# Query and key parts through DRAM in large pieces, high parts first, and an opening in two halves of the sequence

### Which function is being tuned?

```python
# B, T, D = 4, 512, 256; H, KV, DH = 16, 4, 16
q = (x @ Wq).reshape(B, T, H, 2 * DH).transpose(0, 2, 1, 3)
k = (x @ Wk).reshape(B, T, KV, 2 * DH).transpose(0, 2, 1, 3)
v = (x @ Wv).reshape(B, T, KV, 2 * DH).transpose(0, 2, 1, 3)
q1, q2 = rope(q[..., :DH]), rope(q[..., DH:])
k1, k2 = rope(k[..., :DH]), rope(k[..., DH:])          # each repeated for its 4 query heads
a1 = softmax(q1 @ k1.T / 4 + causal);  a2 = softmax(q2 @ k2.T / 4 + causal)
out = (a1 - lam * a2) @ v
out = normalise(out over time and channels of a head) * gn_w + gn_b
x = layernorm(x + 0.8 * out @ Wo)
x = layernorm(x + moe(x))
```

### Which lines change?

The parts in DRAM are laid out by part and query tile, so that what one stack row takes of a query tile is one contiguous run of 8 KB; slots that hold the same part are loaded by one DMA that repeats its source. The SBUF tile of the parts is split into `q_mine` and `k_mine`. SyncE's queue stores and loads the parts, the high ones before the others are made. In the opening VectorE does all the rotations and splits, in two halves of the sequence, and the projections of the second sequence stand between the banks of the first. During the first sequence GpSimd prepares the second from ahead of step 0 on (`PREP_FROM` is -4 there, 5 later); the one-time bias product moves to step 20, and the loads of `wo`, of the shared expert and the zero fill behind the opening's. The core of the diff:

```diff
-HEAD = [("v", 0, 0), ("banks", (0, 0, 8), 0), ("mt", 0, 0), ("banks", (1, 0, 16), 0), ("mt", 1, 0)]
+HEAD = [("v", 0, 0), ("prep", 0, 0), ("prep", 1, 0), ("banks", (0, 0, 8), 0), ("mt", 0, 0)]
+for _k in range(6):
+    HEAD += [("banks", (1, 16 * _k // 6, 16 * (_k + 1) // 6), 0), ("prep", 2 + _k, 0)]
+HEAD.append(("mt", 1, 0))
...
-PREP_FROM = 5
+QGROUPS = ((0, 3, 0), (3, 5, 1), (5, 6, 2))
+PREP_FROM = (-4, 5, 5)
...
+START = [(what, pair, 0) for what, pair in (
+    ("cos", 0), ("sin", 0), ("even", 0), ("odd", 0), ("cos", 1), ("sin", 1), ("even", 1), ("odd", 1), ("rest", 0),
+    ("cos", 2), ("sin", 2), ("even", 2), ("odd", 2), ("rest", 1), ("low", 0), ("rest", 2), ("low", 1))]
+START += [("cos", 0, 1), ("sin", 0, 1), ("low", 2, 0)]
...
+START_CASTS = [(part, pair, half) for half in range(2) for part, pair in ((0, 0), (0, 1), (1, 0), (0, 2), (1, 1), (1, 2))]
...
-    q_parts = nc.dram_tensor("q_parts", (B, 2, DH // 2, 2, 16, 3, QT, P), BF16, kind="Internal").ap()
-    k_parts = nc.dram_tensor("k_parts", (B, 2, P, 3, QT, P), BF16, kind="Internal").ap()
+    q_parts = nc.dram_tensor("q_parts", (B, 3, QT, 2, DH // 2, 16, 2, P), BF16, kind="Internal").ap()
+    k_parts = nc.dram_tensor("k_parts", (B, 3, 2, DH // 2, 16, QT, P), BF16, kind="Internal").ap()
...
-        NCONST = 13
+        NCONST = 10
...
+        def store_q(engine, nb, first, end, qs, written):
+            for h in range(2):
+                if qs == ALL:
+                    engine.dma_start(q_parts[nb, first:end, :, h].rearrange("s q j r a t -> (j r) (s q) (a t)"),
+                                     q_mine[:, h, first:end].rearrange("p s q a t -> p (s q) (a t)")).then_inc(written, 16)
+                    continue
+                for s in range(first, end):
+                    engine.dma_start(q_parts[nb, s, qs, h].rearrange("q j r a t -> (j r) q (a t)"),
+                                     q_mine[:, h, s, qs].rearrange("p q a t -> p q (a t)")).then_inc(written, 16)
...
-                for s in slots:
-                    sp.dma_start(q_stack[s * DH:(s + 1) * DH, qt],
-                                 q_parts[b, :, :, :, :, QPART[s], qt].rearrange("h j a r t -> (h j) (a r) t")
-                                 ).then_inc(q_loaded[qt], 16)
...
+            def load_q(b, qt, parts=(0, 1, 2)):
+                for lo, hi, part in QGROUPS:
+                    if part in parts:
+                        n = hi - lo
+                        sp.dma_start(q_stack[lo * DH:hi * DH, qt],
+                                     q_parts[b, part, qt].rearrange("h j r a t -> (h j) (r a t)").unsqueeze(0).to_broadcast([n, DH, HS * P])
+                                     ).then_inc(q_loaded[qt], 16)
+
+            def load_k(b, parts, qs, loaded):
+                for s in range(SLOTS):
+                    if KPART[s] in parts:
+                        sp.dma_start(k_stack[s * DH:(s + 1) * DH, b % 2, :, qs],
+                                     k_parts[b, KPART[s], :, :, 0:2 * KV, qs].rearrange("h j r q t -> (h j) r (q t)")).then_inc(loaded, 16)
...
+            def move_parts(b):
+                nb = b + 1
+                sp.wait_ge(high_done, b * 3 + 2)
+                store_q(sp, nb, 0, 1, ALL, high_written)
+                sp.wait_ge(high_done, b * 3 + 3)
+                store_k(sp, nb, 0, 1, ALL, high_written)
...
+                load_k(nb, (0,), ALL, k_loaded)
+                sp.wait_ge(st_full, st_at(b, LAST_ST[0], 1))
+                load_q(nb, 0, (0,))
+                sp.wait_ge(prep_done, b * NPREP + PREP_DONE[("low", 1)])
+                store_q(sp, nb, 1, 3, ALL, rest_written)
+                sp.wait_ge(prep_done, b * NPREP + PREP_DONE[("low", 2)])
+                store_k(sp, nb, 1, 3, ALL, rest_written)
+                sp.wait_ge(st_full, st_at(b, LAST_ST[1], 1))
+                load_q(nb, 1, (0,))
+                sp.wait_ge(rest_written, nb * REST_WRITES * 16)
+                load_k(nb, (1, 2), ALL, k_loaded)
+                load_q(nb, 0, (1, 2))
+                load_q(nb, 1, (1, 2))
...
                 max_rows(b, 2, turned_maxima(b, 2, 0))
-                if not prep:
+                if prep:
+                    move_parts(b)
+                else:
                     load_experts(0, 2)
                 max_rows(b, 3, turned_maxima(b, 3, 0))
...
+            qs = HALVES[0]
+            sp.wait_ge(start_high, start_cast(0, 1, 0))
+            store_q(sp, 0, 0, 1, qs, start_high_written[0])
+            sp.wait_ge(start_high, start_cast(0, 2, 0))
+            store_k(sp, 0, 0, 1, qs, start_high_written[0])
+            sp.wait_ge(start_high_written[0], HIGH_WRITES * 16)
+            load_k(0, (0,), qs, near_loaded)
+            load_q(0, 0, (0,))
+            sp.wait_ge(start_dve, START_DONE[("low", 1, 0)])
+            store_q(sp, 0, 1, 3, qs, start_rest_written[0])
+            sp.wait_ge(start_dve, START_DONE[("low", 2, 0)])
+            store_k(sp, 0, 1, 3, qs, start_rest_written[0])
+            sp.wait_ge(start_rest_written[0], START_REST * 16)
+            load_k(0, (1, 2), qs, near_loaded)
+            load_q(0, 0, (1, 2))
+            load_q(0, 1)
             max_rows(0, 0, near_count(HEAD[:HEAD.index(("mt", 0, 0)) + 1]))
+            sp.wait_ge(start_high_written[1], HIGH_WRITES * 16)
+            sp.wait_ge(start_rest_written[1], START_REST * 16)
+            load_k(0, (0, 1, 2), HALVES[1], k_loaded)
+            load_q(0, 2)
+            load_q(0, 3)
             max_rows(0, 1, near_count(HEAD))
+            load_rest()
             body(0, True, False)
...
-            c.link(nc.vector.memset(k_stack[KROWS:P], 1.0))
...
+            nc.gpsimd.memset(k_stack[KROWS:P], 1.0).then_inc(ones_ready, 1)
```

More of the change, by code:

```diff
@@ L163 @@
 MISC_TASKS = ("v", "mt", "norm", "mean", "var", "turn", "project", "tail_project", "retake", "logits",
-              "shared_gate", "shared_up", "shared_down")
+              "shared_gate", "shared_up", "shared_down", "bias")
 def tasks_at(n, ahead, post):
-    return [t for t in TASKS[n] if t[2] == 0 or (t[2] < 0 and ahead) or (t[2] > 0 and post and (ahead or t[:2] not in SHARED))]
+    return [t for t in TASKS[n] if (t[2] == 0 and not (t[0] == "bias" and post)) or (t[2] < 0 and ahead)
+            or (t[2] > 0 and post and (ahead or t[:2] not in SHARED))]
 def body_tasks(ahead, post):
@@ L259, in build @@
         raw = early.take(3 * 2 * T).rearrange("p (a h t) -> p a h t", a=3, h=2)
-        parts = early.take(3 * 3 * T, BF16).rearrange("p (a h s q t) -> p a h s q t", a=3, h=2, s=3, q=QT)
+        q_mine = early.take(2 * 3 * T, BF16).rearrange("p (h s q a t) -> p h s q a t", h=2, s=3, q=QT, a=2)
+        k_mine = early.take(3 * T, BF16).rearrange("p (s h q t) -> p s h q t", h=2, s=3, q=QT)
         q_stack = early.take(QT * HS * P // 2, BF16).rearrange("p (q r t) -> p q r t", q=QT, r=HS)
@@ L395, in build @@
         xres_loaded = sem("xres_loaded")
-        parts_written = sem("parts_written")
-        start_written = sem("start_written")
+        high_written = sem("high_written")
+        rest_written = sem("rest_written")
+        start_high_written = [sem(f"start_high_written{i}") for i in range(2)]
+        start_rest_written = [sem(f"start_rest_written{i}") for i in range(2)]
+        rope_loaded = sem("rope_loaded")
+        wo_loaded = sem("wo_loaded")
+        near_loaded = sem("near_loaded")
+        ones_ready = sem("ones_ready")
         q_loaded = [sem(f"q_loaded{i}") for i in range(QT)]
@@ L485, in build, with raw_q, part_of @@
         block = ctx.enter_context(nc.Block())
-        NCONST = 13
[L489 to L495, removed]
+        NCONST = 10
+        def raw_q(pair, qs):
+            return raw[:, pair].rearrange("p h (q t) -> p h q t", q=QT)[:, :, qs]
+        def part_of(pair, s, qs):
+            return k_mine[:, s, :, qs] if pair == 2 else q_mine[:, :, s, qs, pair]
@@ L496, in prepare @@
+        def prepare(eng, what, pair, rotated, qs):
+            ts = slice(qs.start * P, qs.stop * P)
+            X = raw[:, pair, :, ts]
+            both = [P, 2, ts.stop - ts.start]
             if what == "cos":
[L497 removed]
+                return eng.tensor_tensor(rotated[:, 0, :, ts], X, cos[:, ts].unsqueeze(1).to_broadcast(both), ALU.mult)
             if what == "sin":
[L499 removed]
+                return eng.tensor_tensor(rotated[:, 1, :, ts], X, sin[:, ts].unsqueeze(1).to_broadcast(both), ALU.mult)
@@ L500, in prepare @@
             if what == "even":
-                return eng.tensor_tensor(X[:, 0], rotated[:, 0, 0], rotated[:, 1, 1], ALU.subtract)
+                return eng.tensor_tensor(X[:, 0], rotated[:, 0, 0, ts], rotated[:, 1, 1, ts], ALU.subtract)
             if what == "odd":
-                return eng.tensor_tensor(X[:, 1], rotated[:, 1, 0], rotated[:, 0, 1], ALU.add)
+                return eng.tensor_tensor(X[:, 1], rotated[:, 1, 0, ts], rotated[:, 0, 1, ts], ALU.add)
             if what == "rest":
```

(175 more changed lines are left out.)

57 lines of the change are left out of this document (25 added, 32 removed).

### What did one profiled run look like?

One profiled execution on the slowest core, in us unless ns is written; L12 is line 12 of the kernel. 1 busy time (PEld: TensorE's weight loads), 2 busy tenths in 40 slices (PEclk: granted clock), 3 DMA queues, 4 the chain that ended last, 5 costly groups with the idle time before them and its releaser, 6 DMA issues.

```text
span 962.0 us, 10541 instructions
## 1 busy us (share of the span) xinstructions
PE 775.6 (81%) x3572; PEld 381.8 (40%) x3573; DVE 467.9 (49%) x957; ACT 340.1 (35%) x619; POOL 272.4 (28%) x220
## 2 busy tenths in 40 slices
PE   6147989489978959997894999799997759999970
PEld 3133323244333434443342435344246335555540
DVE  5542687185486537517681764775243501111115
ACT  2201546134535513325452233455641202222213
POOL 3200485001268300104961010212111372111114
PEclk9665989799997979998797999899999879999995
DMA  8596003945001491030039903030572132111105
GB/s 288 146 96 82 1 2 99 102 33 60 19 2 33 104 95 47 1 33 1 2 99 78 79 24 34 1 133 2 174 254 75 49 56 39 44 44 41 41 30 172
DMA packets 93148, 65.32 MB, mean 68 GB/s; under 512 B 59296, under 2 KB 85936, under 8 KB 93072
## 3 DMA queue, kind: packets, MB, share of 16 engines
q1 hardware_dynamic: 87456, 50.97, 32.8%
q10 hardware_dynamic: 3264, 8.65, 2.8%
q0 software_dynamic: 2384, 5.12, 1.5%
HBM read 43.22 MB, written 21.52 MB: 67 GB/s over the span
## 4 chain that ended last, share of the span: by engine, by line
PE 58%; DVE 17%; DMA 8%; SPq 6%; POOL 5%; issue 4%; ACT 2%; ACTq 0%; DVEq 0%; POOLq 0%
PE pv_ps L903 13%; PE wide_ps L998 9%; DVE mneg L1344 6%; PE wide_ps L889 6%; PE s_ps L769 5%; SPq L605 4%; PE pv_ps L1017 4%; PE wide_ps L756 4%; DMA w_exp<-q_parts 3%; PE wide_ps L873 3%; PE wide_ps L858 2%; PE s_ps L770 2%; PE misc L838 2%; POOL sorted_rows L1303 2%; DVE work L1372 2%
## 5 line engine op out<-in xcount | busy, mean ns | idle before, releaser
L1344 DVE TENSOR_REDUCE mneg<-s_ps 128x1 f32<-128x384 f32 (+3 forms) x352 | 215.8, 638 | 188.8 <-PE s_ps L770 184.8
L769 PE MATMUL s_ps<-w_exp 96*128 96x256 bf16 (+3 forms) x512 | 147.2, 328 | 99.1 <-DMA w_exp<-q_parts 67.5
L1131 ACT ACTIVATE w_exp<-wide_ps 128x512 f32<-128x512 f32 x320 | 179.4, 599 | 110.0 <-PE wide_ps L889 108.7
L1273 POOL TENSOR_SCALAR_AFFINE_SELECT w_exp<-w_exp 128x1024 f32<-128x1024 f32 x64 | 70.7, 1107 | 398.2 <-ACT w_exp L1131 398.2
L903 PE MATMUL pv_ps<-w_exp,work 128*64 128x512 f32 x640 | 182.5, 650 | 1.1 <-ACT work L1152 1.0
L889 PE MATMUL wide_ps<-w_exp 98*128 98x512 bf16 x320 | 124.0, 397 | 10.3 <-ACT w_exp L1131 6.6
L769 PEld LDWEIGHTS s_ps<-w_exp 96*128 96x128 bf16 x512 | 53.4, 105 | 147.9 <-DMA w_exp<-q_parts 69.4
L770 PE MATMUL s_ps<-mask,identb 128*128 128x128 bf16 x512 | 107.7, 237 | 0.0
L889 PEld LDWEIGHTS wide_ps<-w_exp 98*128 98x128 bf16 x320 | 31.9, 103 | 151.9 <-ACT w_exp L1131 85.5
L998 PE MATMUL wide_ps<-w_exp,tables 128*128 x184 | 87.7, 621 | 2.4 <-ACT tables L1193 0.5
L1152 ACT COPY work<-pv_ps 128x512 f32<-128x512 f32 x64 | 37.5, 585 | 98.9 <-PE pv_ps L903 98.0
(11 more groups left out here) (172 smaller groups left out, 920.5 us busy)
## 6 DMA issues: line engine op xcount, KB each, us to landing
w_exp<-q_parts SPq DMA_DIRECT2D x96, 128.0 KB, 8.9
w_exp<-w_up_in SPq DMA_DIRECT2D x8, 1024.0 KB, 8.3
q_parts<-w_exp ACTq DMA_DIRECT2D x12, 384.0 KB
work<-x_in SPq DMA_DIRECT2D x8, 512.0 KB, 4.1
w_exp<-w_down_in SPq DMA_DIRECT2D x8, 512.0 KB, 9.2
w_exp<-k_parts SPq DMA_DIRECT2D x24, 128.0 KB, 4.4
sorted_rows<-y SPq DMA_DIRECT2D x1, 2944.0 KB, 13.7
tables<-sorted_rows SPq DMA_DIRECT2D x23, 128.0 KB, 2.0
```

The source lines that it names most:

```text
L769: nc.tensor.matmul(o, q_stack[0:KROWS, qt, hs, :], keys[0:KROWS, gs, 0:qt + 1, :], start=True, stop=False)
L1131: nc.scalar.activation(probs[:, n % NP, s], st_bank(v), ACT.Exp, scale=float(DH) ** -0.5).then_inc(st_done, 1)
L1273: nc.gpsimd.affine_select(out=e, in_=e, compare_op=ALU.is_ge, fill=0.0, base=0, pattern=[[0, 8], [1, P]], channel_multiplier=-1).then_inc( ...
L1344: nc.vector.tensor_reduce(out=mneg[:, qt, rows[0]:rows[-1] + 1], in_=s_ps[:, (v - 1) % 2, 0:len(rows) * w].rearrange("p (r k) -> p r k", r ...
```

### How long did it take before?

| | |
|---|---|
| time, median of 3 | 962.69 us (961.79 to 971.33) |
| profiled execution | 963.81 us, span 962.0 us |
| busy: PE, DVE, ACT, POOL | 81%, 49%, 35%, 28% |
| DMA | 93148 packets, 65.32 MB; 59296 under 512 B |
| q1, the hardware queues' direct DMAs | 87456 packets, 50.97 MB, 32.8% of 16 engines |
| loads of the query stack (L605) | 96 of 128 KB, median 8.9 us from issue to landing |
| loads of the key stack (L614) | 24 of 128 KB, median 4.4 us |
| chain that ended last | PE 58%, DVE 17%, DMA 8%, SyncE's queue 6%, POOL 5% |

### What was expected?

TensorE waits bound the kernel, for query parts and the second sequence's input in the opening and for query stacks at three later boundaries; 962.7 - 31 (opening) - 31 (boundaries) - 3 (clock) gives about 898 us, range 882 to 916.

### Faster or slower?

Run time went up by 0.68%.

| | before | after |
|---|---|---|
| time, median of 32 runs each | 963.0 us | 969.98 us |
| ratio, with its 95% interval | | 1.0068 (1.0054 to 1.0083) |
| profiled execution; its span | 963.81; 962.0 us | 969.13; 967.2 us |
| q1: packets, share of 16 engines | 87456, 32.8% | 50912, 20.7% |
| TensorE waits for query parts, 0 to 700 us | 67.5 us | 31.1 us |

What follows compares the result with a forecast made beforehand.

Steps and rivals of the forecast that it cites:

- With 3 loads for 6, in 8 KB runs, issued well before they are used, nearly all should go: Query stack loads at sequence boundaries: nearly all of 36.5 us of TensorE waits in four waits should go; 31 us counted.
- The other side: Strongest rival: stores on SyncE's queue delay maxima rows and tile 3 loads, each sequence gains a longer wait; 985 us, 0.02.
- The opening, 31 us forecast: Before the first banks and around the second sequence's input and projections: earlier query parts and hidden work save 31 us.
- 18 forecast: Opening: the first bank starts near 40 instead of 58 us, 18 us less.
- 13 forecast: Opening: the second sequence's input load, 7.2 us, leaves the path, and 6 us of its 13.6 us projections are hidden.
- the last parts of the first half: Opening: VectorE starts near 13 us, and the first half's last query parts are on their way near 24 us.
- The boundaries, 31 us: Between sequences: of 36.5 us of TensorE waits for query parts nearly all go, less some taken back; 31 us.
- the clock, 3 us: Whole kernel: a steadier TensorE keeps its clock, worth a few us more, counted as 3 us.

### Why the forecast failed

The kernel came out at 969.98 us, 0.7% slower, where 898 us and a gain of 31 us in the opening, 31 at the boundaries and 3 from the clock had been forecast.

**The cause.** The new loads of the query stack repeat their source for the slots that share a part, and a load of that form ran on two or three of the 16 DMA engines (a narrow load). With that form alone taken back (a load for each slot, the same 8 KB runs, bytes and order) the kernel took 912.5 us, 57 us less. With that form alone put into the kernel before, it took 1045.4 us (one execution) beside 962.6. While such loads ran, the trace shows a DMA share of 0.12 and 50 GB/s, where the kernel before had 1.44 and 97 GB/s with packets of 256 bytes and a load for each slot gave 0.96 and 121 GB/s. The Trainium skill states this in "DMA: Bandwidth & Descriptors", section "Why a DMA increments its semaphore by 16 and not by 1": the number of engines is the largest up to 16 that divides the slowest dimension longer than 1 of both sides. The traces agree, with 0.12 of 16, or 1.9 engines, at 8 KB runs and, scaled by the full share of 1.44, 2.7 of 16 at 256 bytes.

**"With 3 loads for 6, in 8 KB runs, issued well before they are used, nearly all should go": this is the step that failed.** It took fewer and larger packets for a faster load and never asked how many engines would carry them. The waits it spoke of did go: of 36.5 us for query parts (36.1 at the three boundaries, 0.4 still in the opening) nothing is left at the boundaries. But the loads were merely issued earlier, on the queue that also carries the maxima rows of tile 3, 16 KB that the next tile's exponentials need at once. Their store landed after 14 to 18 us instead of 1.7, and TensorE waited 10.9, 23.4 and 22.9 us in the three sequences. The second and third sequences became 11.4 and 9.9 us longer than before.

**The other side had been named, mostly with the wrong culprit.** The forecast gave as its strongest rival that stores on SyncE's queue would hold up the loads of maxima rows, so that each sequence gained a longer wait than it lost, at 985 us, with a chance of 0.02 for slower. The victim and the form were right. What held the rows up were mostly the slow loads: with a load for each slot the stores stood where they had, and 40.6 of the 57.8 us of waits went. With the rows moved to ScalarE's queue and the slow loads kept, 33.9 us were left. The stores had a smaller part. In the second sequence the rows were ready 6.7 us before their own store was issued, because the queue was waiting for the store of the lower key parts, 11.3 us until it landed, and then issued seven loads; with a load for each slot that store landed in 6.6 us and the rows' store came 1.9 us after the rows. A chance of 0.02 was far too small for a path that the diff shows plainly.

**The opening, 31 us forecast.** It gave 17.2 us. The first bank stood at 51.8 us instead of near 40 as forecast, because its own stack came by the same narrow loads. With a load for each slot the first bank stood at 42.6 us and the first exponential 29.8 us earlier than before, so the term as a whole was right. Its pieces came out near the forecast too: the first bank 15.5 us earlier (18 forecast), and 14.3 us less from there to the first exponential (13 forecast), with the wait for the second sequence's input gone. But the last parts of the first half left at 31 us, not at 24, and what made up for it is not shown. High parts first, halves on VectorE and projections among the banks were never tried one by one, and TensorE's granted clock in the opening was 0.83 with a load for each slot, 0.71 before, so a part of the gain may be the clock's.

**The boundaries, 31 us, and the clock, 3 us.** Even with a load for each slot the rest of the kernel gained only 50.5 - 29.8 = 20.7 us where these two terms promised 34: 13.5 in the first sequence, 3.1 and 4.6 in the next two. There the same waits for maxima rows, 9.0 and 7.6 us, took back most of 11.2 and 12.3 us. With the rows sent first as well the time was 907.4 us (0.9388 of before, against 0.9476), and waits of 2.2 to 3.0 us for query parts took the place of those for rows. Of 65 us that were forecast, about 50 came in the one variant and 58 in the other. So the sum was too large by 7 to 15 us even without the slow form, nearly all of it at the boundaries. One reason is that the transfer stays: with all engines busy the loads moved 121 to 156 GB/s in stretches of 3 us, not many times the 97 of before. Another may be the time at which the parts are made. In the first sequence GpSimd starts on the next one's parts ahead of step 0, and with a load for each slot no wait for rows is left there; in the next two it starts in step 5, and the loads of the lower parts meet the maxima rows. An earlier start in these two wasn't tried, so that is argued and not shown. The clock's 3 us can't be read from any run alone: for the same 3572 matmuls TensorE was busy 775.6 us before, 765.8 after and 763.4 with a load for each slot, but how much of that reached the time stays open.

### What carries over to other kernels?

Count the DMA engines that a load can use, not only its packets: a repeated source as the outermost dimension left most of them idle here, and the sign of it in the profile was a low DMA share beside a long time to land. When transfers are issued earlier or moved to one queue, list the small urgent ones behind them; a wait that vanishes may come back under another tile's name, so compare the sum of waits, not the one that was attacked. Where a change has several parts, ask of each alone whether its load has the shape that the old one had.

### What did the runs show of the hardware?

- The rate of one DMA engine depends on how many share the work: 8 KB runs moved 50 GB/s on about two engines, 25 or so each, but 121 GB/s on 16, 7.6 each; 256-byte runs moved 52 GB/s on about 2.7 and 97 GB/s on 16. Spreading by a factor of eight brought a factor of 2.4. What sets the rate at 16 engines no run here shows. The Trainium skill, "SBUF — State Buffer", section "Door 1: The DMA port swizzle (why `[64,N]` ≈ `[32,N]`)", says that bandwidth depends on how many of 16 ports the partitions reach, and its table gives partitions 0 to 15 four ports, 104 GB/s measured at 1 MiB and about 109 GB/s as the limit. The stretches of 3 us looked at here lie above that, 121 GB/s and up to 156 (291 to 294 us with the rows first as well), with loads into several neighbouring groups of 16 partitions in flight together. No run changed the partitions, so whether the ports matter here stays open.
- A small transfer on a queue of its own, ScalarE's, still took up to 10.9 us to land while narrow loads from SyncE's queue were under way, against 1.7 us in calm.
- Runs of 8 KB moved 121 to 156 GB/s in stretches of 3 us with all engines at work, runs of 256 bytes 97 GB/s. They were also quicker to issue: six loads of 128 KB took SyncE's queue 2.6 us with 8 KB runs (from 141.3 us, a load for each slot), 18 took 22.9 us with 256-byte runs (from 171.7 us, the kernel before), 0.4 against 1.3 us for one.
